# A transformer block on Trainium2: the token stage's elementwise work placed anew among VectorE, ScalarE, GpSimd and PSUM

## What was changed

The rounding of the angles goes from VectorE to ScalarE, which adds the large constant and writes the result to PSUM. The multipliers, the coarse powers (`preP`, `pimP`), the cosines and the product `q2` lie in PSUM, so that nearly every long operation of VectorE in this stage has one operand there. The coarse powers are made on VectorE, and ScalarE copies one of them to `pre` for GpSimd. The product `q3` goes from GpSimd to VectorE, and the sum `gim` from VectorE to GpSimd. The matmuls' sums use four banks in place of eight. All four fine angles are reduced ahead of the first chunk. Group 0's low halves are made on VectorE, and ScalarE copies both halves of the results of three chunks, with a high half between. ScalarE's table load ahead of the attention comes behind `x_high`.

```diff
-POOLED = [a[0] != "w" or a[1] == 0 for a in PIECES]
+POOLED = [a[0] != "w" for a in PIECES]
...
+    pH = lambda q, hh: m.bank[2 * (q % 2) + hh][own(hh)].rearrange("p (j c a) -> p j c a", j=CHUNK, c=SEQS)
+    multP = m.bank[3][:, 0:MC + FINE]
+    CUT = HALF // MC
+    coarse_cut = ((slice(0, CUT), m.bank[0]), (slice(CUT, HJ), m.bank[6]))
+    fineP = [m.bank[i][:].rearrange("p (j n) -> p j n", j=CHUNK) for i in (1, 2, 4, 5)]
+    preP, pimP = (m.bank[i][:].rearrange("p (j n) -> p j n", j=HJ) for i in (4, 5))
+    cosP = lambda q: m.bank[6 + q % 2][:].rearrange("p (j n) -> p j n", j=CHUNK)
+    q2P = lambda q: m.bank[6 + q % 2][:].rearrange("p (j c a) -> p j c a", j=CHUNK, c=SEQS)
...
-        nc.gpsimd.tensor_tensor(d1, by_coarse(la), mc, ALU.mult).then_inc(dec_arg, 1)
+        nc.gpsimd.tensor_tensor(d1, by_coarse(la), coarse_of(mult), ALU.mult).then_inc(dec_arg, 1)
...
-    def powers(pool):
-
-        pool.wait_ge(dec_done, 1)
-        pool.wait_ge(coarse_trig, 1)
-        nc.gpsimd.tensor_tensor(pim, s1[:, :, 0:COARSE], d1[:, :, 0:COARSE], ALU.mult).then_inc(coarse_done, 1)
-        nc.gpsimd.tensor_tensor(pre, c1[:, :, 0:COARSE], d1[:, :, 0:COARSE], ALU.mult).then_inc(coarse_done, 1)
+            nc.gpsimd.tensor_tensor(d2[:, chunk(q), :], by_fine(la, q), fine_of(mult), ALU.mult).then_inc(dec_arg, 1)
 
     def factors(pool, q):
 
-        pool.wait_ge(coeffs, 1)
-        pool.wait_ge(coarse_done, 2)
+        pool.wait_ge(coeffs, 2)
+        pool.wait_ge(pre_kept, 1)
         positive(pool, g_im, q)
-        nc.gpsimd.tensor_tensor(q3, outer(0, q), inner(pim, q), ALU.mult)
         nc.gpsimd.tensor_tensor(q4, outer(1, q), inner(pre, q), ALU.mult).then_inc(g_pool, 1)
         pool.wait_ge(fine_trig, q + 1)
         pool.wait_ge(dec_done, q + 2)
         nc.gpsimd.tensor_tensor(s2[:, chunk(q), :], s2[:, chunk(q), :], d2[:, chunk(q), :], ALU.mult).then_inc(fine_im, 1)
+        pool.wait_ge(g_pool, q + 1)
+        pool.wait_ge(q3_ready, q + 1)
+        nc.gpsimd.tensor_tensor(gim[:, chunk(q)], q3[:, q % 2], q4, ALU.add).then_inc(g_im, 1)
...
+            for hh in range(HH):
+                positive(pe, m.h_copied[hh], q - 1)
...
+    def keep_multipliers(act):
+        act.wait_ge(mult_in, 16)
+        a(multP, mult, ACT.Copy).then_inc(mult_kept, 1)
+
+    def round_coarse(act):
+        act.wait_ge(angles, 1)
+        for js, to in coarse_cut:
+            n = (js.stop - js.start) * MC
+            last = a(to[:, 0:n].rearrange("p (j n) -> p j n", n=MC), t1[:, js, :], ACT.Identity, bias=m.magic[:])
+        last.then_inc(rounds, 1)
+
+    def round_fine(act, q):
+        act.wait_ge(angles, q + 2)
+        a(fineP[q], t2[:, chunk(q), :], ACT.Identity, bias=m.magic[:]).then_inc(rounds, 1)
...
+        a(s2[:, chunk(q), :], t2[:, chunk(q), :], ACT.Sin, scale=2 * PI)
         act.wait_ge(mags, q + 2)
-        a(c2[:, chunk(q), :], c2[:, chunk(q), :], ACT.Sin, bias=m.halfpi[:], scale=-2 * PI).then_inc(fine_trig, 1)
+        positive(act, g_re, q - 1)
+        a(cosP(q), c2[:, chunk(q), :], ACT.Sin, bias=m.halfpi[:], scale=-2 * PI).then_inc(fine_trig, 1)
+
+    def keep_powers(act):
+        act.wait_ge(powers_done, 1)
+        a(pre, preP, ACT.Copy).then_inc(pre_kept, 1)
...
-        def reduced(t, k, angle, by, signal):
-
-            after(done(v.tensor_tensor(t, angle, by, ALU.mult)))
-            after(done(v.tensor_scalar(k, t, MAGIC, None, ALU.add)))
-            f = lambda x: x.rearrange("p j n -> p (j n)")
-            v.scalar_tensor_tensor(f(t), f(k), MAGIC, f(t), ALU.subtract, ALU.subtract).then_inc(signal, 1)
-
-        def fine(q):
-            reduced(t2[:, chunk(q), :], c2[:, chunk(q), :], by_fine(u, q), mf, fine_turns)
-
-        def fine_real(q):
+        def angle(q):
+            v.tensor_tensor(t2[:, chunk(q), :], by_fine(u, q), fine_of(multP), ALU.mult).then_inc(angles, 1)
+
+        def turn(q):
+            dve.wait_ge(angles, q + 2)
+            dve.wait_ge(rounds, q + 2)
+            t = flat(t2[:, chunk(q), :])
+            v.scalar_tensor_tensor(t, flat(fineP[q]), MAGIC, t, ALU.subtract, ALU.subtract).then_inc(fine_turns, 1)
+
+        def turn_coarse():
+            dve.wait_ge(angles, 1)
+            dve.wait_ge(rounds, 1)
+            for js, at in coarse_cut:
+                t = flat(t1[:, js, :])
+                last = v.scalar_tensor_tensor(t, at[:, 0:(js.stop - js.start) * MC], MAGIC, t, ALU.subtract, ALU.subtract)
+            last.then_inc(coarse_turns, 1)
+
+        def factor(q):
+
+            v.tensor_tensor(q1, outer(0, q), inner(preP, q), ALU.mult)
             dve.wait_ge(fine_trig, q + 1)
             dve.wait_ge(dec_done, q + 2)
-            v.tensor_tensor(c2[:, chunk(q), :], c2[:, chunk(q), :], d2[:, chunk(q), :], ALU.mult).then_inc(fine_re, 1)
-
-        def factor(q):
-
-            positive(dve, g_re, q)
-            v.tensor_tensor(q1, outer(0, q), inner(pre, q), ALU.mult)
-            after(done(v.tensor_tensor(q2, outer(1, q), inner(pim, q), ALU.mult)))
-            v.tensor_tensor(gre[:, chunk(q)], q1, q2, ALU.subtract).then_inc(g_re, 1)
-            fine_real(q)
-            dve.wait_ge(g_pool, q + 1)
-            f = lambda x: x.rearrange("p j c a -> p (j c a)")
-            v.scalar_tensor_tensor(f(gim[:, chunk(q)]), f(q3), -1.0, f(q4), ALU.mult, ALU.subtract).then_inc(g_im, 1)
+            v.tensor_tensor(c2[:, chunk(q), :], cosP(q), d2[:, chunk(q), :], ALU.mult).then_inc(fine_re, 1)
+            dve.wait_ge(fine_re, q + 1)
+            after(done(v.tensor_tensor(q2P(q), outer(1, q), inner(pimP, q), ALU.mult)))
+            v.tensor_tensor(gre[:, chunk(q)], q1, q2P(q), ALU.subtract).then_inc(g_re, 1)
+            positive(dve, g_im, q - 1)
+            v.tensor_tensor(q3[:, q % 2], outer(0, q), inner(pimP, q), ALU.mult).then_inc(q3_ready, 1)
+            dve.wait_ge(g_re, q + 1)
...
+        dve.wait_ge(mult_kept, 1)
+        v.tensor_tensor(t1, by_coarse(u), coarse_of(multP), ALU.mult).then_inc(angles, 1)
+        angle(0)
+        angle(1)
+        turn_coarse()
+        angle(2)
+        angle(3)
...
+        v.reciprocal(den, den).then_inc(coeffs, 1)
+        turn(0)
+        turn(1)
...
+        turn(2)
+        turn(3)
+        dve.wait_ge(fine_turns, CHUNKS)
+        v.tensor_tensor(preP, c1[:, :, 0:COARSE], d1[:, :, 0:COARSE], ALU.mult).then_inc(powers_done, 1)
+        v.tensor_tensor(pimP, s1[:, :, 0:COARSE], d1[:, :, 0:COARSE], ALU.mult)
...
+        dve.wait_ge(powers_done, 1)
+        dve.wait_ge(pre_kept, 1)
         for q in range(CHUNKS):
             factor(q)
-            if q + 2 < CHUNKS:
-                fine(q + 2)
-            if q >= 2:
-                copy_dve(dve, q - 2, 1)
...
         def _(pool):
             tok["decays"](pool)
-            tok["powers"](pool)
             for q in range(CHUNKS):
                 tok["factors"](pool, q)
-            for k in range(PAIRS):
-                wts["low_pool"](pool, k)
             att["constants_low"](pool)
 
             for n, k in aside:
@@ -1245,26 +1287,35 @@
         @block.scalar
         def _(act):
             tok["multipliers"](act)
+            tok["keep_multipliers"](act)
+            tok["round_coarse"](act)
             tok["decay_coarse"](act)
+            for q in range(2):
+                tok["round_fine"](act, q)
             tok["trig_coarse"](act)
-            for q in range(2):
-                tok["trig_fine"](act, q)
+            for q in range(2, CHUNKS):
+                tok["round_fine"](act, q)
+            tok["trig_fine"](act, 0)
+            tok["keep_powers"](act)
+            tok["trig_fine"](act, 1)
             tok["decay_fine"](act)
             for q in range(2, CHUNKS):
                 tok["trig_fine"](act, q)
             act.preload_act_table_set("sqrt_and_others")
-            for k in range(PAIRS):
-                wts["high"](act, k)
             for q in range(CHUNKS):
                 tok["copy"](act, q, 0)
+                if q < CHUNKS - 1:
+                    tok["copy"](act, q, 1)
+                    wts["high"](act, q)
+            wts["high"](act, CHUNKS - 1)
             for i in range(4):
                 for t in range(TILES):
                     norm["keep"](act, t, i)
             norm["root"](act)
             norm["normalise_act"](act)
-            act.preload_act_table_set("natural_log_exp_and_others")
             norm["high"](act, 0)
             norm["high"](act, 1)
+            act.preload_act_table_set("natural_log_exp_and_others")
 
             def between(n, name):
                 for k in highs.get((n, name), []):
@@ -1289,15 +1340,19 @@
         @block.vector
         def _(dve):
             nc.vector.memset(m.halfpi[:], PI / 2)
+            nc.vector.memset(m.magic[:], MAGIC)
             nc.vector.memset(m.eps[:], EPS).then_inc(small, 1)
             tok["vector"](dve)
-            for q in range(CHUNKS - 2, CHUNKS):
-                tok["copy_dve"](dve, q, 1)
+            for k in range(2):
```

(98 more changed lines are left out.)

## What the kernel has to compute

```python
# token stage: (32 sequences, 64 channels H, 64 states N) -> h (32, 64, 1024)
A = exp(A_abslog + 1j * A_phase); dtA = log(A)
Cc = C * (A - 1.0) / dtA
K = exp(dtA[:, :, None] * arange(1024))          # decay times cos and sin of a growing angle
h = 2.0 * einsum('chn,hnl->chl', Cc, K).real
h = h + attention(layernorm(h), Wq, Wk, Wv, Wo)  # 32 heads over 8 key/value groups
h = h + ffn(layernorm(h), gate_w, base_w, base_b, lora_A, lora_B)
```

## The kernel as it stood

| what | value |
|---|---|
| time, median of 3 runs | 365.46 us (365.23 to 365.57) |
| profiled execution's own time | 365.88 us |
| its span on the slowest core (core 1) | 364.1 us |
| spans of the 8 cores | 358.2 to 364.1 us |
| TensorE, VectorE, ScalarE, GpSimd busy | 297.3, 276.4, 219.1, 67.5 us |
| of the first 50 us: VectorE busy, TensorE busy | 46.4, 11.0 us |
| 50 to 60 us: TensorE busy, granted clock | 7.17 us, 0.50 |
| start of the transposes L381, their time | 56.51 us, 3.65 us |
| start of the first projection L639 | 67.50 us |
| ScalarE's table load L1265 | 64.14 us, 1.28 us |
| ScalarE's `x_high` L447 (four) | 65.43 us, 2.07 us |
| 100 to 200 us: TensorE busy | 93.64 us |

### Profiler output for the unedited kernel

The page is one execution under the profiler, slowest core; times in us unless marked ns, Lnnn a source line. Parts: engine busy times, 40 slices in busy tenths (PEclk is TensorE's granted clock), DMA queues, the critical chain, the costliest instruction groups (busy, mean ns, idle before and its releaser), DMA issues. The chain is left out here.

```text
span 364.1 us, 5832 instructions; the slowest of 8 cores (358.2 to 364.1 us)
## 1 busy us (share of the span) xinstructions
PE 297.3 (82%) x2030; PEld 177.1 (49%) x2030; DVE 276.4 (76%) x486; ACT 219.1 (60%) x547; POOL 67.5 (19%) x41
## 2 busy tenths in 40 slices
PE   0025435899989999999999999999668999999896
PEld 0024334656637556566475665665323444445452
DVE  6999986756889888898897988977766575646541
ACT  4614915935795978977969778576666255502100
POOL 6476693000040120400402100000000000003100
PEclk9999956689999999999999999999989989999999
DMA  6900067090275484663744740193064999000011
GB/s 125 319 18 3 0 142 206 9 263 21 88 184 194 117 246 112 213 234 95 235 141 154 228 144 0 52 294 117 2 231 132 321 320 343 39 0 2 0 43 74
DMA packets 10253, 49.71 MB, mean 137 GB/s; under 512 B 1520, under 2 KB 2160, under 8 KB 8176
## 3 DMA queue, kind: packets, MB, share of 16 engines
q1 hardware_dynamic: 10080, 49.29, 44.0%
q10 hardware_dynamic: 144, 0.04, 0.1%
HBM read 48.28 MB, written 1.05 MB: 135 GB/s over the span
## 5 line engine op out<-in xcount | busy, mean ns | idle before, releaser
L639 PE MATMUL bank<-group,x_high 128*128 128x256 f16 (+1 forms) x256 | 85.1, 333 | 1.8 <-DVE x_low L452 1.8
L640 PE MATMUL bank<-group,x_high 128*128 128x256 bf16 (+1 forms) x256 | 85.0, 332 | 0.0
L641 PE MATMUL bank<-group,x_low 128*128 128x256 f16 (+1 forms) x256 | 84.9, 332 | 0.0
L967 PE MATMUL bank<-group,oT 128*128 128x512 f16 (+1 forms) x256 | 61.1, 401 | 1.4 <-DVE group L560 1.4
L509 DVE TENSOR_TENSOR group<-stage,group 128x1536 bf16<-128x1536 f32 x28 | 48.8, 1750 | 0.3 <-ACT group L499 0.3
L220 PE MATMUL bank<-base_parts,work 64*64 64x64 f32 x256 | 14.7, 312 | 40.6 <-DVE base_parts L300 40.6
L499 ACT ACTIVATE group<-stage 128x1536 f16<-128x1536 f32 x32 | 46.7, 1509 | 0.0
L967 PEld LDWEIGHTS bank<-group,oT 128*128 128x128 bf16 x256 | 25.7, 102 | 35.2 <-issue 16.8
L759 ACT ACTIVATE work<-bank,work 128x128 f32<-128x128 f32 x64 | 22.6, 366 | 27.3 <-issue 15.3
L560 DVE TENSOR_TENSOR group<-stage,group 128x2048 bf16<-128x2048 f32 x12 | 27.4, 2288 | 11.5 <-ACT group L555 11.4
L639 PEld LDWEIGHTS bank<-group,x_high 128*128 128x128 f16 x256 | 25.4, 99 | 20.4 <-issue 8.4
(11 more groups left out here) (179 smaller groups left out, 555.8 us busy)
## 6 DMA issues: line engine op xcount, KB each, us to landing
stage<-in_wqkv SPq DMA_DIRECT2D x32, 768.0 KB, 5.2
stage<-in_wo SPq DMA_DIRECT2D x12, 1024.0 KB, 7.6
stage<-in_base SPq DMA_DIRECT2D x8, 512.0 KB, 3.7
work<-in_wo SPq DMA_DIRECT2D x4, 1024.0 KB, 14.0
out_rows<-h_rows SPq DMA_DIRECT2D x4, 256.0 KB, 2.4
stage<-in_ag SPq DMA_DIRECT2D x1, 544.0 KB, 8.2
bias<-in_base_b SPq DMA_DIRECT2D x1, 512.0 KB, 12.6
stage<-in_lb SPq DMA_DIRECT2D x1, 512.0 KB, 3.3
```

What stands on the lines that cost most here:

```text
L639: mm(out, xh[:, c, tok], wv[0], start=(c == 0), stop=False, skip_group_check=True)
L640: mm(out, xh[:, c, tok], wv[1], start=False, stop=False, skip_group_check=True)
L641: last = mm(out, xl[:, c, tok], wv[0], start=False, stop=(c == KC - 1), skip_group_check=True)
L967: last = nc.tensor.matmul(Y[t][y][:], m.oT[:, t, head, :], w, start=(head == 0 and part == 0), stop=(head == HEADS - 1 and part == 1))
```

## A guess before measuring

VectorE, slowed by GpSimd, was taken to bound the kernel up to the first projection. With 15.5 us off the path to the last `gim`, net gain about 16: 365.5 - 16 = 349.5 us, 345.5 to 354 in 8 cases of 10.

## On the chip

Run time went down by 4.5%.

| | before | after |
|---|---|---|
| time, median | 365.51 us (365.23 to 365.67, 4 runs) | 348.91 us (348.11 to 349.77, 4 runs) |
| ratio, 95% interval | | 0.9547 (0.9523 to 0.9571) |
| profiled execution's own time, span of its slowest core | 365.88, 364.1 us | 349.77, 347.9 us |
| first `gim` done, last `gim` done (start of the matmuls behind it) | 24.6, 51.6 us | 21.2, 35.3 us |
| first projection on TensorE | 67.5 us | 50.3 us |

The kernel is 16.6 us faster; forecast were 16. All of it lies ahead of the first projection, which starts 17.2 us earlier; the profiled span is 16.2 us shorter.

The account below looks back on a forecast made before the run.

Parts of the forecast that it names:

- The coarse part: Token stage ahead of the first chunk: paced by ScalarE's tables and sines, it should still end near 18.5 us.
- the pace: Token chunks: GpSimd, at some 4.4 us a chunk with waits, becomes slower than VectorE's 3.5 to 3.7 us.
- Four chunks of that: End of the token chunks: 18.5 + 4 x 4.4 = 36 us for the last `gim`, against 51.6.
- The stages behind the last `gim`: Up to the first projection: table load off the path, 1.28 us; fourth low half takes back about 0.5, third perhaps 0.3.
- The slow low halves beside the last chunk: Group 0's low halves hold GpSimd 13.6 us and stretch a VectorE product to 3.58 us; the change removes them there.
- The stages behind: Later stages, bound by TensorE: they shift as they are, so the net gain stays about 16 us.
- The way to the other side: Token chunks: PSUM operands do not free VectorE, 20 products take 1.6 us each, about 367 us; slower given 0.025.

## Afterwards

### Why the prediction was right

The time was forecast at 349.5 us and measured at 348.91. The profiled span shows the parts: 16.3 us at the last `gim` (forecast 15.5) and 0.9 between it and the first projection (forecast 0.5); 1.0 of their sum was given back later (forecast nothing). That the total is so close is in part luck, as the steps below show. The main cause is the one named: operands in PSUM take away the interference between VectorE and GpSimd. With the same instructions in the same order, and those operands laid in SBUF, the last `gim` came at 45.5 instead of 35.3 us and the first projection about 10 us later; so without the PSUM operands 10.1 of those 16.3 us are gone. The other parts of the change, the swap of `q3` and the sum above all, were not all undone one by one. Beside GpSimd a 128x512 product of VectorE took 1.45 to 1.77 us from SBUF and 0.68 to 0.70 with one operand in PSUM. By the Trainium skill (SBUF — State Buffer, Who interferes with whom), VectorE's second SBUF input comes through an interface that it shares with GpSimd. By the same page of the Trainium skill (Summary: rules for kernel authors), whichever of the two issues second is blocked until the first has finished. The traces agree: each stretched product, with both inputs in SBUF, ended 0.55 us behind the GpSimd instruction beside it, and GpSimd's sum took 1.58 us instead of 1.27 where VectorE's product had started first.

- The coarse part was to end near 18.5 us as before, paced by ScalarE's tables and sines: this step failed, by 2.7 us. The first chunk product started at 15.8. VectorE set that start, not ScalarE: with the six rounding instructions back on VectorE it started 3.1 us later, with the later inputs of that execution taken off, and with the operands in SBUF 3.5 us later, at 19.3. Neither part would have bought anything here without the other: undoing one costs more than the 2.7 us.
- GpSimd was to become the pace, at 4.4 us a chunk: the mechanism was right, the size was off. It measured 3.7. The terms, 1.4 for `q4`, 1.7 for `s2` and 1.4 for the sum, make 4.5 already without a wait (and the one `q4` in the rows named took 1.55). They had been taken from the kernel before, where VectorE held GpSimd up; free of it the three took 1.08, 1.28 and 1.27 us, with 0.17 us of wait.
- Four chunks of that were to end at 36 us: right at 35.3, but by offsetting errors. The start was 2.7 us early and the second and third chunk went 0.7 us faster each. The first took 5.4 us, 1.0 more than the forecast, as its sum waited for VectorE's last product, and the last took 6.7 us, 2.3 more: at the pace of 3.7 us it was held for another 3.0, because VectorE's first two low halves have both inputs in SBUF and stretched GpSimd's last two instructions from 1.28 to 2.78 us. The prediction placed those low halves "ahead of the last copy" and did not ask what GpSimd was doing then. With one wait that holds them back until the last `gim`, both instructions took 1.27 us and the kernel 342.7 us, on a chip where the variant with the low halves on GpSimd took 344.6; on a third chip the changed kernel itself took 345.0 and 346.1.
- The stages behind the last `gim` were to gain 0.5 us net: 1.3 by the table load that comes behind `x_high`, less 0.5 for the fourth low half and 0.3 for the third and ScalarE's last high half. From the last matmuls of the token stage to the first projection the profile went from 15.9 to 15.0 us, a gain of 0.9. All of it lies between the second transposes and the projection, 4.42 us before and 3.53 after on every core: `x_high` follows the transposes 1.4 us sooner, and the fourth low half (1.75 us, ahead of `x_low` in VectorE's queue) takes 0.5 back. The 0.3 was not paid: from the last matmuls to the second transposes it is 11.5 us on the slowest core of both. No experiment took this apart.
- The slow low halves beside the last chunk were to go: true of the kernel before, where moving them alone advanced the last `gim` by 5.5 us and the first projection by about 4. In the changed kernel the same move is worth nothing: with the low halves back on GpSimd the first projection started at 48.4 to 49.0 us, against 49.3 to 50.9. There GpSimd makes the last `gim` itself, so its low halves start behind it, at 32.4 us, when VectorE's last product is over. Two parts of the change, the swap of `q3` and the sum and the move of the low halves, cure the same cost, and their gains do not add.
- The stages behind were to shift as they are: the first projection moved by 17.2 us and the profiled span by 16.2, the median time by 16.6; 0.6 to 1 us is given back later. The slowest core is another one in each profile; core by core the projection moved by 15.4 to 18.2 us and the span by 11.4 to 17.5, so 0.6 to 4.0 go back. Where was not settled; the granted clock in the first 10 us of the projection also differs from core to core (0.76 to 0.99 after the change, 0.79 to 0.97 before).

The way to the other side, that PSUM operands do not free VectorE and the kernel takes 367 us, is ruled out by the products of 0.68 to 0.70 us with GpSimd at work.

### What to carry to other kernels

Where VectorE and GpSimd work side by side, look at each VectorE instruction for a second operand in SBUF before counting instructions: laying one of the two in PSUM was worth more here (10.1 us at the last `gim`) than either move of work that was tested (3.1 us for the rounding, 5.5 for the low halves in the kernel before), and it speeds up GpSimd too. Cost a plan with durations taken while the other engine idles, and then walk through what both engines run in each microsecond, including what is moved in to fill a gap: the filler brought the collision back. Test the parts of a change one by one, for two parts that cure one cost do not add up.

### What the runs showed of the hardware that was not expected

Very short VectorE instructions can be held for more than a microsecond beside GpSimd: a `tensor_scalar` on 32 columns took 1.08 us where another of the same shape took 0.18 (L354 and L365 after the change), and a `scalar_tensor_tensor` on one column, whose two inputs are columns in SBUF, 1.53 instead of 0.16 (L465, with the low halves back on GpSimd). Both ended within 0.05 us of the GpSimd instruction beside them. VectorE after the change:

```profile
6.85 0.26 DVE L353 TENSOR_TENSOR work<-work 128x32 f32<-128x32 f32 x1
7.03 1.08 DVE L354 TENSOR_SCALAR work<-work 128x32 f32<-128x32 f32 x1
8.15 0.19 DVE L355 TENSOR_TENSOR work<-work 128x32 f32<-128x32 f32 x1
```

The same 64 float32 matmuls of a chunk took 3.68 us or 2.08. The columns of this view of the changed kernel are the stretch, its length, TensorE busy with its instructions, granted clock, share and rate of DMA:

```profile
21.20:24.50 3.30, 3.30 (x64) 1.00 0.00 1
24.90:26.90 2.00, 2.00 (x64) 1.00 0.04 8
28.60:30.60 2.00, 2.00 (x64) 1.00 0.00 0
35.30:39.00 3.70, 3.68 (x64) 0.50 0.78 239
```

The last stretch is at half the granted clock, 1.2 GHz; the first, in full grant (2.4 GHz), follows 21 us of idleness and is nearly as slow. In the kernel before, each chunk came after 3.8 us of idleness or more and took 3.3 to 3.7 us, with the granted clock at 1.00 in the first three. Chunks that followed within 1.7 us of the one before took 2.08. So the granted clock alone does not tell the speed behind an idle stretch. With one wait added on VectorE that holds the first two low halves back, the last chunk was released 2.5 to 3.2 us earlier, after 1.6 us of idleness instead of 4.6, and fell among the fast ones: 2.08 instead of 3.68 us. What decides it was not tested.
